# Edge groups with a destination window of their own size, in a graph, mixing and expert layer on one core

**Profiler page.** One profiled execution on the slowest core, in us unless ns is written; L12 is line 12 of the kernel. 1 busy time (PEld: TensorE's weight loads), 2 busy tenths in 40 slices (PEclk: granted clock), 3 DMA queues, 4 the chain that ended last, 5 costly groups with the idle time before them and its releaser, 6 DMA issues.

```text
span 599.9 us, 8429 instructions
## 1 busy us (share of the span) xinstructions
PE 515.4 (86%) x2683; PEld 352.5 (59%) x2685; DVE 374.4 (62%) x1049; ACT 253.5 (42%) x514; POOL 88.2 (15%) x93
## 2 busy tenths in 40 slices
PE   1879999899989999999999999845999999877800
PEld 1334444344579888899999998722555455444400
DVE  5888778788875565378881324964656566445245
ACT  1889787699535442066662223421222222121100
POOL 3001111000000000000000000043444445331100
PEclk9999999899999999999999999976999999899965
DMA  9400000000110019500061007979899999999668
GB/s 312 157 1 2 0 2 1 2 1 2 26 45 0 1 23 383 218 1 2 0 241 75 0 1 291 410 288 397 302 410 413 416 413 415 415 416 374 222 219 317
DMA packets 29290, 108.19 MB, mean 180 GB/s; under 512 B 5003, under 2 KB 5900, under 8 KB 21436
## 3 DMA queue, kind: packets, MB, share of 16 engines
q1 hardware_dynamic: 19004, 88.10, 37.2%
q0 software_dynamic: 5120, 10.26, 4.5%
q10 hardware_dynamic: 5120, 9.26, 4.4%
HBM read 95.50 MB, written 18.63 MB: 190 GB/s over the span
## 4 chain that ended last, share of the span: by engine, by line
PE 69%; DMA 11%; DVE 9%; SPq 4%; issue 3%; ACT 3%; DVEq 1%; POOL 0%; POOLq 0%
PE PS L485 8%; PE PS L484 8%; PE PS L486 8%; PE PS L758 8%; PE PS L773 7%; DMA BIG<-in_we 5%; PE PS L559 5%; PE PS L522 5%; PE PS L514 4%; PE PS L588 4%; PE PS L589 4%; SPq L1454 4%; DMA BIG<-y_rows 2%; PE PS L548 2%; PE PS L747 2%
## 5 line engine op out<-in xcount | busy, mean ns | idle before, releaser
L484 PE MATMUL PS<-ROUND 128*128 128x416 f32 (+3 forms) x232 | 83.8, 361 | 0.0
L485 PE MATMUL PS<-ROUND 128*128 128x416 f32 (+3 forms) x232 | 83.6, 360 | 0.0
L486 PE MATMUL PS<-ROUND 128*128 128x416 f32 (+3 forms) x232 | 83.4, 360 | 0.0
L773 PE MATMUL PS<-BIG 128*64 128x512 f32 x232 | 55.5, 597 | 1.4 <-issue 0.8
L884 DVE TENSOR_TENSOR BIG<-PS,BIG 128x280 f32 x92 | 41.2, 448 | 20.8 <-PE PS L548 15.0
L983 DVE BATCH_NORM_STATS2 BST<-BIG 128x6 f32<-128x416 f32 (+1 forms) x36 | 20.7, 590 | 43.8 <-ACT BIG L1320 35.2
L588 PE MATMUL PS<-ROUND 128*128 128x416 f32 (+3 forms) x120 | 44.5, 371 | 2.3 <-DVE ROUND L900 1.8
L866 DVE TENSOR_SCALAR BIG<-BIG 128x280 f16<-128x280 f16 x157 | 45.6, 326 | 0.0
L484 PEld LDWEIGHTS PS<-ROUND 128*128 128x128 f32 (+1 forms) x232 | 43.6, 188 | 2.6
L486 PEld LDWEIGHTS PS<-ROUND 128*128 128x128 f32 (+1 forms) x232 | 43.6, 188 | 2.5
L485 PEld LDWEIGHTS PS<-ROUND 128*128 128x128 f32 (+1 forms) x232 | 43.6, 188 | 2.3
(11 more groups left out here) (233 smaller groups left out, 905.4 us busy)
## 6 DMA issues: line engine op xcount, KB each, us to landing
BIG<-in_we SPq DMA_DIRECT2D x54, 1024.0 KB, 19.7
XA<-in_we SPq DMA_DIRECT2D x6, 1024.0 KB, 20.8
y_rows<-KVB SPq DMA_DIRECT2D x19, 256.0 KB
BIG<-y_rows SPq DMA_DIRECT2D x9, 512.0 KB, 8.5
BIG<-in_we SPq DMA_DIRECT2D x8, 512.0 KB, 11.0
BIG<-in_wqkvp ACTq DMA_DIRECT2D x3, 1024.0 KB, 15.7
XA<-in_x SPq DMA_DIRECT2D x9, 256.0 KB, 8.9
xx_rows<-XA ACTq DMA_DIRECT2D x9, 256.0 KB
```

The source lines that it names most:

```text
L484: mm(o, ah, bh, start=first, stop=False)
L485: mm(o, ah, bl, start=False, stop=False)
L486: return mm(o, al, bh, start=False, stop=last)
L773: ins = mm(PS[64 * j:64 * j + 64, b, :], HT[:, s, 128 * f2 + 64 * j:128 * f2 + 64 * j + 64], buf[:, 1024 + 512 * f2:1024 + 512 * f2 + 512] ...
```

**Old kernel.**

- median of 3 runs: 599.38 us (598.11 to 599.69)
- the profiled execution: 601.82 us, span 599.9 us
- PE, PEld busy: 515.4 us (86%), 352.5 us (59%)
- DVE, ACT, POOL busy: 374.4 us (62%), 253.5 us (42%), 88.2 us (15%)
- key one-hots, L866: 157 on DVE, 326 ns mean
- products, L548: 157 on PE
- window additions, L884: 92 on DVE, 448 ns mean, 20.8 us idle before them

**Computes.**

```python
dst = jnp.minimum((1250 * uniform(key, (20000,)) ** 2.0).astype(int32), 9999)   # then sorted, src with it
...
xn = _layernorm(x)
agg = jax.ops.segment_sum(xn[src], dst, num_segments=N)      # N = 1250
h = (1.0 + eps) * xn + agg
...
x = x + gnn(xn, src, dst) + mix(xn)
x = x + ffn(layernorm(x))
```

**Patch.** The number of tiles in a group and the width of its window are chosen together, by a recursion over the list that weighs tiles, columns and groups; the width follows from the expected range of destinations plus a margin. There are 69 groups, with windows of 4 to 44 destinations. The order of the steps is spread over the front part by the same weights. The keys are the source block times the group's width, so a table of widths (one column for each tile) is loaded between the edges and the check table, ahead of the node rows, and VectorE has one more step in making the keys and one in checking them. The column numbers that the one-hots are compared with go to 440. The matrix loses its spare columns, and a window's start is held low enough that it stays inside.

```diff
@@ -1,6 +1,7 @@
 import concourse.bass as bass
 from concourse import mybir
 from contextlib import ExitStack
+import math
 
 F32 = mybir.dt.float32
 I32 = mybir.dt.int32
@@ -19,8 +20,7 @@
 NE = 20000
 ET = 157
 WIN = 28
-WKEY = NT * WIN
-ATW = N + WIN
+WMAX, KSLOT = 44, 960
 OHG = 4
 SPREAD = 15
 BATCH = [(0, 1), (1, 3), (3, 6), (6, 10)]
@@ -35,18 +35,27 @@
     return min(128, N - 128 * i)
 
 
+def window(t, m):
+
+    a, b = 128 * t, min(128 * (t + m), NE)
+    sigma = math.sqrt(128 * m) * N * max(a + b, 256) / (NE * NE)
+    return 2 * math.ceil((N * (b * b - a * a) / (NE * NE) + 2 + 6 * sigma) / 2)
+
+
 def edge_groups():
 
+
+    best, pick = [0.0] * (ET + 1), [None] * ET
+    for t in reversed(range(ET)):
+        for m in range(1, min(4, ET - t) + 1):
+            w = window(t, m)
+            work = m * (33 + w) + 2 * (16 + w) + (best[t + m])
+            if w <= WMAX and 5 * m * w <= KSLOT // 2 and (pick[t] is None or work < best[t]):
+                best[t], pick[t] = work, (t, m, w)
     out, t = [], 0
     while t < ET:
-        m = 1
-        while m < 4 and t + m < ET:
-            a, b = 128 * t, min(128 * (t + m + 1), NE)
-            if N * (b * b - a * a) > 20 * NE * NE:
-                break
-            m += 1
-        out.append((t, m))
-        t += m
+        out.append(pick[t])
+        t += pick[t][1]
     return out
 
 
@@ -66,9 +75,10 @@
     spent = 0
     at(11.2, "prep", 0)
     at(17.0, "prep", 1)
-    for g, (_, m) in enumerate(GRP):
-        t = 13.6 + 96 * spent / sum(q + 1.5 for _, q in GRP)
-        spent += m + 1.5
+    work = [m * (33 + w) + 2 * (16 + w) for _, m, w in GRP]
+    for g, w in enumerate(work):
+        t = 13.6 + 96 * spent / sum(work)
+        spent += w
         at(t - 2.3, "oh", g)
         at(t, "atm", g)
         at(t + 0.8, "ata", g)
@@ -312,7 +322,7 @@
         HTHf = HTH.bitcast(F32)
         XN, XNL, XNH = by(big(XN0, 5120), NT), by(rounded(XN0, 5120), NT), by(rounded(XN0 + 5120, 5120), NT)
         XNHf, XNLf = XNH.bitcast(F32), XNL.bitcast(F32)
-        AT16 = by(big(AT0, 6390).bitcast(F16), NT)
+        AT16 = by(big(AT0, 6250).bitcast(F16), NT)
         ATR = [rounded(AT0 + 6400 + 418 * s, 418) for s in range(3)]
         QT = by(big(QT0, 5000), 4)
         QZL, QZH = by(rounded(QT0, 5000), 4), by(rounded(RW0, 5000), 4)
@@ -323,13 +333,13 @@
         WK, WQ = by(big(RW0, 2048), 4), by(big(RW0 + 2048, 2048), 4)
         PHI = [TMP[:, 0, :], TMP[:, 2, :], big(KK0, 512), big(KK0 + 512, 512)]
         BK, BP = big(BR0, 512), KSB[:, :, :].rearrange("p r e -> p (r e)")
-        KEYOH = big(XT0 + 5000, OHG * 2 * WKEY).bitcast(F16).rearrange("p (g m w) -> p g m w", g=OHG, m=4)
+        KEYOH = by(big(XT0 + 5000, OHG * KSLOT // 2).bitcast(F16), OHG)
         SRCOH = big(XT0 + 7240, OHG * 256).bitcast(F16).rearrange("p (g m w) -> p g m w", g=OHG, m=4)
         KEYF, SMF, NSM = (big(XT0 + 8264 + ET * q, ET) for q in range(3))
-        IOTA16 = big(XT0 + 8740, 144).bitcast(F16)
+        IOTA16 = big(XT0 + 5000 + OHG * KSLOT // 2, NT * WMAX // 2).bitcast(F16)
         DIF = by(big(XT0 + 8884, 512).bitcast(F16), 8)
         WP = by(big(OH0, 2048), 4)
-        CHK = by(big(KK0, 2 * ET).bitcast(I32), 2)
+        CHK, WCOL = by(big(KK0, 2 * ET).bitcast(I32), 2), big(KK0 + 3 * ET, ET)
         SELB = big(XT0 + 9868, 128)
         KBI, REL, ORD = (big(XT0 + 9396 + ET * q, ET) for q in range(3))
         FRWi = big(KK0 + 2 * ET, ET)[0:1, :].bitcast(I32)
@@ -458,7 +468,7 @@
         IT, IS = big(26640, 1)[0:M2, :].bitcast(I32), big(26641, 1)[0:M2, :].bitcast(I32)
         DSTC, SRCC = EDG[:, 1, :], EDG[:, 0, :]
         NKEY = {"key": 1, "bad": 2, "flag": 3}
-        TILES = [0] + [t + m for t, m in GRP]
+        TILES = [0] + [t + m for t, m, _ in GRP]
         SRC_ON_ACT = [g % 3 != 0 for g in range(NG)]
 
         def stored(sems, last, n):
@@ -538,15 +548,15 @@
                     ins.then_inc(full[b], 1)
                 elif kind == "atm":
                     g, (b, use) = step[1], bank(("at", step[1]))
-                    t0, m = GRP[g]
+                    t0, m, w = GRP[g]
                     if SRC_ON_ACT[g]:
                         pe.wait_ge(s_soa, sum(SRC_ON_ACT[:g + 1]))
                     else:
                         pe.wait_ge(s_sod, TILES[g + 1] - sum(GRP[q][1] for q in range(g) if SRC_ON_ACT[q]))
                     for q in range(m):
                         pe.wait_ge(s_koh, t0 + q + 1)
-                        ins = mm(PS[:, b, 0:WKEY], SRCOH[:, g % OHG, q, :], KEYOH[:, g % OHG, q, :], start=(q == 0),
-                                 stop=(q == m - 1))
+                        ins = mm(PS[:, b, 0:NT * w], SRCOH[:, g % OHG, q, :], KEYOH[:, g % OHG, NT * w * q:NT * w * (q + 1)],
+                                 start=(q == 0), stop=(q == m - 1))
                     ins.then_inc(full[b], 1)
                 elif kind == "qmm":
                     r, c, k = step[1:]
@@ -790,25 +800,28 @@
 
             KBIi, SMIi = KBI.bitcast(I32), ORD.bitcast(I32)
             dve.wait_ge(sd_cst, 16)
-            V.tensor_copy(IOTA16, IOTA).then_inc(s_oh, 1)
+            V.tensor_copy(IOTA16[:, 0:288], IOTA)
+            V.tensor_scalar(IOTA16[:, 288:NT * WMAX], IOTA[:, 0:NT * WMAX - 288], 288.0, None, ALU.add).then_inc(s_oh, 1)
             dve.wait_ge(s_pool, 1)
 
             for step in order:
                 kind = step[0]
                 if kind == "prep" and step[1] == 0:
-                    dve.wait_ge(sd_edg, 32)
+                    dve.wait_ge(sd_edg, 48)
                     V.tensor_scalar(KBIi, SRCC, 7, None, ALU.arith_shift_right)
                     V.tensor_tensor(REL, DSTC, CHK[:, 1, :], ALU.subtract)
                     link(V.tensor_scalar(SMIi, SRCC, 127, None, ALU.bitwise_and))
                     link(V.tensor_copy(SMF, SMIi))
                     V.tensor_scalar(NSM, SMF, -1.0, None, ALU.mult)
                     link(V.tensor_copy(KBI, KBIi))
-                    V.scalar_tensor_tensor(KEYF, KBI, float(WIN), REL, ALU.mult, ALU.add).then_inc(s_key, 1)
+                    link(V.tensor_tensor(KBI, KBI, WCOL, ALU.mult))
+                    V.tensor_tensor(KEYF, KBI, REL, ALU.add).then_inc(s_key, 1)
                 elif kind == "prep":
-                    dve.wait_ge(sd_edg, 64)
+                    dve.wait_ge(sd_edg, 80)
                     V.memset(EST[:, 2:3], 0.0)
                     link(V.tensor_tensor(ORD, CHK[:, 0, :], DSTC, ALU.subtract))
                     V.tensor_reduce(EST[:, 1:2], ORD, AX.X, ALU.min)
+                    link(V.scalar_tensor_tensor(REL, REL, float(WIN), WCOL, ALU.add, ALU.subtract))
                     V.tensor_reduce(EST[:, 0:1], REL[:, 0:ET - 1], AX.X, ALU.max)
                     link(V.tensor_copy(EST[0:32, 2:3], REL[0:32, ET - 1:ET]))
                     V.tensor_tensor(KBI[0:1, 0:ET - SPREAD], FRWi[:, SPREAD:ET], FRWi[:, 0:ET - SPREAD], ALU.subtract)
@@ -855,7 +868,7 @@
                     V.tensor_tensor(KS32[:, :, :], BD[:, 48:80].unsqueeze(1).broadcast_to([128, 4, 32]),
                                     PS[:, b2, 0:4].unsqueeze(2).broadcast_to([128, 4, 32]), ALU.mult).then_inc(moved[b2], 1)
                 elif kind == "oh":
-                    g, (t0, m) = step[1], GRP[step[1]]
+                    g, (t0, m, w) = step[1], GRP[step[1]]
                     if g == 0:
                         dve.wait_ge(s_key, NKEY["key"])
                         dve.wait_ge(s_oh, 1)
@@ -863,8 +876,8 @@
                         b, use = at_of(("at", g - OHG))
                         dve.wait_ge(full[b], use)
                     for q in range(m):
-                        V.tensor_scalar(KEYOH[:, g % OHG, q, :], IOTA16[:, 0:WKEY], KEYF[:, t0 + q:t0 + q + 1], None,
-                                        ALU.is_equal).then_inc(s_koh, 1)
+                        V.tensor_scalar(KEYOH[:, g % OHG, NT * w * q:NT * w * (q + 1)], IOTA16[:, 0:NT * w],
+                                        KEYF[:, t0 + q:t0 + q + 1], None, ALU.is_equal).then_inc(s_koh, 1)
                     if not SRC_ON_ACT[g]:
                         for q in range(m):
                             V.tensor_scalar(SRCOH[:, g % OHG, q, :], IOTA16[:, 0:128], SMF[:, t0 + q:t0 + q + 1], None,
@@ -872,16 +885,17 @@
                 elif kind == "ata":
                     g, (b, use) = step[1], at_of(("at", step[1]))
                     if g == 0:
-                        dve.wait_ge(sd_edg, 64)
-                    first = dve.value_load(LOROW[0:1, g:g + 1], min_val=0, max_val=N - 1)
+                        dve.wait_ge(sd_edg, 80)
+                    w = GRP[g][2]
+                    first = dve.value_load(LOROW[0:1, g:g + 1], min_val=0, max_val=N - w)
                     if g:
                         bp, up = at_of(("at", g - 1))
                         dve.wait_ge(moved[bp], up)
                     else:
                         dve.wait_ge(s_pool, 2)
                     dve.wait_ge(full[b], use)
```

(19 more changed lines are left out.)

**Estimate beforehand.** TensorE was taken to set the time wherever fed, from about 13 to 135 us, with idling early and late. Terms -2.5 - 3.5 + 1.5 + 0.5 = -4 us gave 595.2 us, range 590.5 to 600.

**Outcome.** Run time stayed within half a per cent, down by 0.43%.

The changed kernel takes 596.37 us (median of 6 runs, 595.12 to 597.38) against 599.08 us for the kernel before in the same measurement (6 runs, 597.76 to 599.84): ratio 0.9957, 95% interval 0.9939 to 0.9974. It is faster by 2.7 us.

The account below looks back on a forecast made before the run.

Parts of the forecast that it names:

- Late additions: Near 105 to 120 us: pairs halve VectorE's window additions, giving back 3.5 of 4.6 us.
- Early narrow windows: Early stretch: cheaper VectorE additions and one-hots in eleven four-tile groups remove about 2.5 us of TensorE idling.
- the way to the other side: ScalarE paces the early part, TensorE waits longer, wider late matmuls cost in full: near 602.5 us; slower given 0.11.
- TensorE's own work: Pairs add about 0.02 us to each of 74 tiles on TensorE, 1.5 us, most of it on the path.
- The extra load: Load ahead of the node rows, plus the extra key steps: costs about 0.5 us.
- The two wrong terms: Early TensorE idling, -2.5 us, and TensorE's wider pair products, +1.5 us.

**Why the prediction was right in sum and wrong in two of its terms.**

**Main cause.** The change made the kernel faster because edge tiles late in the list go in pairs: from tile 91 on there are 36 window additions, where the kernel before had 61, and so fewer waits in the late stretch where TensorE waited for VectorE's additions. With single tiles and windows of 28 put back from tile 91 on (66 additions), and all else as in the change, the kernel took 599.48 us, against 598.94 us for the kernel before in the same measurement; the change took 596.37 us against 599.08. From the tenth set of node-tile transposes to the graph layer's first broadcast, TensorE's profile shows 67.77 us before, 67.78 us with the singles put back, and 66.23 us with pairs. VectorE is the engine: before the change TensorE waited three times near 108 us for an addition (2.4 us), with pairs once (1.11 us). Splitting the addition of each late pair in two, with matmuls and one-hots left alone, made 610.56 us, a larger dose than single tiles, while splitting ScalarE's late one-hots left 597.08 us. Whether the fewer additions themselves or the fewer turns of the two PSUM banks that they empty count for more was not separated.

**Late additions: near.** The prediction expected 3.5 of 4.6 us back from idling and a lowered clock near 105 to 120 us. TensorE's idling from the tenth transposes to the key sums fell from 2.38 to 1.11 us, and the granted clock there rose from 0.91 to 1.00 over some 20 us, which by an estimate is worth 1.8 us (0.09 of 19.81 us): 3.1 us together. The share of the clock is not firm: with the singles put back it stayed at 1.00 there, and the late part took just as long as before the change, with 2.76 us more idling than with pairs.

**Early narrow windows: wrong sign.** The prediction took 2.5 us off TensorE's early idling because each four-tile group would cost VectorE less. It counted eleven such groups up to tile 44, with windows averaging 14; the formula in the diff makes eight, up to tile 32, averaging 11. Additions and one-hots did get cheaper (an early addition 0.27 us for 0.45), but from the first to the fourth transposes TensorE idled 8.40 us instead of 6.56, and its clock there fell from 1.00 to 0.95, by an estimate 1.6 us of 31.56. The step that failed: the closer packing was taken for a deduction from a gain, and it was larger than the gain. With weights that count columns, narrow groups come sooner, and ScalarE, whose 1.2 us for a group's differences did not shrink, met two groups instead of one ahead of the second node tile's normalization. With the tiles put back at their old places the second transposes came 7.85 us after the first instead of 8.85, and idling was 5.15 us. The prediction had named ScalarE as the way to the other side, near 602.5 us; the loss came, but the stretch behind gave it back.

**TensorE's own work: wrong sign too.** The prediction added 1.5 us for the wider products of the pairs. The late part behaves so: with pairs TensorE is busy 1.21 us more than with singles there. But the prediction priced the early narrowing only as VectorE's, and took key columns over all tiles to fall by 3%; by the formula in the diff they fall by 8%, from 43,960 to 40,520. Packed early and narrow, those products left the full stretch between the fourth and the tenth transposes, which fell from 52.65 to 50.68 us with seven tiles fewer in it. That gave the early loss back: both stretches together take 82.24 us with the packing and 82.20 us without it (two tiles more are done by then), 83.74 us before the change.

**Narrow windows were not needed.** With no window under 24, and so 5,900 key columns more and the early groups less closely packed, the kernel took 594.54 us (ratio to before 0.9936, 0.9912 to 0.9961; with the change 0.9957, 0.9939 to 0.9974). These intervals overlap, so it is not shown to be faster than the change, only that widening costs nothing that can be measured.

**The extra load: right.** 0.5 us were forecast for the width table and the key steps; the kernel before with that load alone begins its transposes at 12.46 us instead of 11.82, the changed kernel at 12.58. All seven profiles with the load begin them at 12.32 to 12.87 us; there is one profile without it.

**Sum.** Forecast -4 us, measured -2.7 us (about -1.6 to -3.7 by the interval of the ratio). The two wrong terms had opposite signs, -2.5 and +1.5 us, and made up for each other in part; so far the nearness is luck. In the two profiles the transposes start 0.76 us later, the two stretches up to the tenth transposes lose 1.50 us, and the part from there to the graph layer's first broadcast 1.54 us: -2.28 us, and this is kept into the experts (2.35 us near 500 us). Only the late part of this is firm. From the first to the fourth transposes, where four kernels are one and the same program (the change, the singles put back and the two with late work split), they took 31.56, 32.64, 31.55 and 32.66 us. Their tenth transposes start at 94.82 to 95.80 us, against 95.56 us before the change, so what the early part gives beyond its late start does not stand clear of this scatter. Nor is it settled how it divides between narrower windows and larger groups.

**What the addition costs.** Groups of VectorE after the change: line, engine, operation, shape, count, busy, mean ns of one, idle before.

```profile
L898 DVE TENSOR_TENSOR BIG<-PS,BIG 128x260 f32 x8 | 3.4, 429 | 2.8 <-PE PS L558 2.5 <-issue 0.3
L898 DVE TENSOR_TENSOR BIG<-PS,BIG 128x440 f32 x3 | 1.9, 618 | 2.0 <-PE PS L558 1.8 <-issue 0.2
```

180 columns more take 189 ns more, 1.05 ns each, so some 156 ns of each addition are fixed. Two singles of 280 columns cost 2 x 448 = 896 ns (the mean before), a pair of 440 columns 618 ns. The Trainium skill, page "VectorE: DVE Perf Modes", section "The TRN2 errata", gives (N + 151) / 0.96 ns for an fp32 tensor_tensor add, as measured at N of 512 and 2048. Worked out for 440 columns this is an estimate of 616 ns, and the trace agrees with 618.

**What to carry to other kernels.**

Ask of each engine which stretch it limits, and judge a change that regroups work by that stretch first: here none of the gain was left when the small additions of one late stretch were put back to one for each tile, though the pairs cost TensorE columns. When work is repacked by new weights, look at what each in-order engine then has ahead of its next critical step; an engine whose part did not get cheaper is the one that pays. A loss ahead of a saturated stretch may be given back in it, so compare the time at a mark behind both.

**What the runs showed of the hardware.**

In the graph layer all these kernels have a wait of 1.78 us on TensorE for VectorE, which ends at 172 to 177 us (at 187 us with the additions split). Behind it the clock fell to half for about 3 us in some profiles and not in others. TensorE around that wait in the kernel before, and then in the kernel with no window under 24 (stretch, length, busy, granted clock, DMA, GB/s):

```profile
175.00:178.00 3.00, 1.57 (x8) 0.98 0.00 0
178.00:181.00 3.00, 3.00 (x11) 0.50 0.03 5
```
```profile
170.00:173.00 3.00, 1.22 (x7) 1.00 0.00 0
173.00:176.00 3.00, 3.00 (x18) 1.00 0.00 0
176.00:179.00 3.00, 3.00 (x18) 1.00 0.00 0
```

From the graph layer's first broadcast of the attention denominators to its second this makes 22.5 us (before, after, singles put back, additions split) or 20.9 us (the other four profiles): 1.6 us, more than half of the effect studied. It is not put down to a change, as the kernel before has it and the same kernel with the width load alone has not. 0.50 is the lower of the two levels, 1.2 of 2.4 GHz. The Trainium skill, page "TensorE: Matmul & The Clock Gate", section "Part 1: The HAM clock gate (the 'warmup' mystery)", says of a kernel's start that the number of its slow matmuls varies from run to run of the same kernel. The eight profiles, four against four behind this wait, fit that, but each is of another kernel, so that one kernel does both is not shown.
